# Output projection and feed-forward of a gated attention layer joined into one stage, by pairs of row tiles

**Trace summary.** One profiled execution on the slowest core, in us unless ns is written; L12 is line 12 of the kernel. 1 busy time (PEld: TensorE's weight loads), 2 busy tenths in 40 slices (PEclk: granted clock), 3 DMA queues, 4 the chain that ended last, 5 costly groups with the idle time before them and its releaser, 6 DMA issues. The chain is left out here.

```text
span 1972.1 us, 36355 instructions
## 1 busy us (share of the span) xinstructions
PE 1644.1 (83%) x14206; PEld 837.6 (42%) x14220; DVE 1807.1 (92%) x2501; ACT 1396.1 (71%) x1326; POOL 1342.9 (68%) x1194
## 2 busy tenths in 40 slices
PE   8799999688888888888888888888888877735646
PEld 4445555234444444444444444444444433313323
DVE  7699999799999999999999999999999947568887
ACT  4434444488888888888888888888888833597771
POOL 0022222199999999999999999999999974044440
PEclk9899999789999999999999999999999988867778
DMA  6624444476776776777786777776777751000001
GB/s 214 221 78 147 133 150 137 115 133 118 143 146 125 142 142 119 148 139 127 143 137 128 146 129 134 144 129 133 146 130 134 117 171 43 6 0 6 17 22 43
DMA packets 608556, 233.34 MB, mean 118 GB/s; under 512 B 540928, under 2 KB 575744, under 8 KB 608000
## 3 DMA queue, kind: packets, MB, share of 16 engines
q1 hardware_dynamic: 607136, 228.13, 55.9%
q0 software_dynamic: 576, 1.57, 0.2%
q10 hardware_dynamic: 672, 1.31, 0.2%
HBM read 68.68 MB, written 27.26 MB: 49 GB/s over the span
## 5 line engine op out<-in xcount | busy, mean ns | idle before, releaser
L795 DVE TENSOR_SCALAR_CACHE_REDUCE att_scaled<-att_scores,layer_nsq 128x1536 f32<-128x1536 f32 (+1 forms) x768 | 1199.5, 1641 | 11.6 <-PE att_scores L767 11.3
L859 ACT ACTIVATE att_pairs<-att_scaled,att_bias_row 128x4096 uint8<-128x4096 f32 x256 | 950.3, 3712 | 185.7 <-POOL att_bias_row L807 143.9
L815 POOL CAST att_probsT<-att_pairsT 128x2048 bf16<-128x2048 uint8 x512 | 954.8, 1894 | 31.7 <-DMA att_pairsT<-att_pairs 18.6
L767 PE MATMUL att_scores<-first_k_head,first_q_head 96*128 96x512 bf16 x1024 | 295.2, 393 | 75.7 <-DVE att_scaled L795 62.9
L767 PE MATMUL att_scores<-att_k_head,att_q_head 96*128 96x512 bf16 x1024 | 286.3, 382 | 65.1 <-DVE att_scaled L795 58.7
L778 PEld LDWEIGHTS att_ps_o<-att_v_head,att_probsT 128*128 128x128 bf16 x8192 | 243.0, 96 | 62.4 <-POOL att_probsT L815 1.6
L778 PE MATMUL att_ps_o<-att_v_head,att_probsT 128*128 128x32 bf16 x8192 | 244.9, 176 | 1.1 <-POOL att_probsT L815 1.1
L754 PE MATMUL att_ps_o<-first_k_head,first_q_head 96*128 96x512 bf16 x768 | 208.9, 382 | 4.5 <-ACT layer_o_sum L851 4.4
L754 PE MATMUL att_ps_o<-att_k_head,att_q_head 96*128 96x512 bf16 x768 | 207.6, 379 | 1.3 <-ACT layer_o_sum L851 1.3
L767 PEld LDWEIGHTS att_scores<-first_k_head,first_q_head 96*128 96x128 bf16 x1024 | 80.0, 98 | 221.3 <-DVE att_scaled L795 155.0
L767 PEld LDWEIGHTS att_scores<-att_k_head,att_q_head 96*128 96x128 bf16 x1024 | 78.9, 97 | 200.9 <-DVE att_scaled L795 143.1
(11 more groups left out here) (155 smaller groups left out, 1914.5 us busy)
## 6 DMA issues: line engine op xcount, KB each, us to landing
k_parts<-kv_k_stage SPq DMA_DIRECT2D x16, 768.0 KB, 4.7
q_w_in<-in_L_ffn_w_dram SPq DMA_DIRECT2D x32, 256.0 KB, 2.9
kv_weights_ctx_in<-in_ctx_dram SPq DMA_DIRECT2D x32, 256.0 KB, 4.7
kv_weights_w_in<-in_L_ffn_w_dram SPq DMA_DIRECT2D x32, 256.0 KB, 3.1
v_raws<-kv_v_stage SPq DMA_DIRECT2D x16, 512.0 KB, 4.3
att_v_raw<-v_raws SPq DMA_DIRECT2D x32, 256.0 KB, 3.1
att_k_head<-k_parts SPq DMA_DIRECT2D x96, 64.0 KB, 2.7
first_k_head<-k_parts SPq DMA_DIRECT2D x84, 64.0 KB, 2.7
```

What stands on the lines that cost most here:

```text
L767: last = pe.matmul(buffer[:, x:x + 512], q_head[slot][:, at:at + P], k_head[slot][:, STARTS[j] + x:STARTS[j] + x + 512], start=True, stop= ...
L795: dve.tensor_scalar(scaled[u][:, STARTS[j]:STARTS[j] + WIDTHS[j]], scores[(g * NCH + j) % 2][:, 0:WIDTHS[j]], kept["nsq"][:, g:g + 1], Non ...
L815: pool.tensor_copy(probsT[g % C_BUFS][:, parity * HALF:(parity + 1) * HALF, :].rearrange("p k q -> p (k q)"), turned.rearrange("p (n two) ...
L859: act.activation(pairs[g % R_BUFS][:, :].bitcast(U8).rearrange("p (c two) -> p two c", two=2), scaled[u][:, :].rearrange("p (two c) -> p t ...
```

**Timings so far.**

| | us |
|---|---|
| median of 3 executions | 1969.79 (1969.7 to 1977.13) |
| the profiled execution | 1973.93 |
| its span | 1972.1 |

**Reference program.**

```python
# attention: out = probabilities @ v, 2048 rows x 512 (its quantisation is left out here)
x = x + tanh(g_xattn) * (out @ Wp + bp)

def act_quant(x):       # one step per row
    scale = 127.0 / clip(max(abs(x)), 1e-05)
    return clip(round(x * scale), -128.0, 127.0) / scale

def bitlinear158(x, w, b):          # weights are -1, 0 or 1 times one step
    return einsum('bsd,od->bso', act_quant(rms_norm(x)), weight_quant(w)) + b

h = silu(bitlinear158(_layernorm(x), w1, b1))     # 512 -> 2048
h = gelu(h)                                       # exact
h = layer_norm(h, ln_g, ln_b)
x = x + tanh(g_ffn) * bitlinear158(h, w2, b2)     # 2048 -> 512
```

**Change tried.** mix and feed_forward become one stage, finish, of eleven rounds over eight pairs of tiles. Round r projects pair r, quantises it and turns its integers; takes pair r-1 through the first product, SiLU, GELU and the deviation; norms, quantises and turns pair r-2; and takes pair r-3 through the second product.

- The first bias is added in TensorE's accumulation: GpSimd splits b1 into three bfloat16 parts in project_keys_values, and for each row the inverse of its step into three as well; one matmul of nine rows per 512 columns adds their products. ScalarE then reads the sum from PSUM, 1,024 columns at a time, with the step as the scale of its SiLU.
- The second norm is two VectorE passes over 2,048 values in place, (h - mean) * ln_g and then * rstd + ln_b. Before it was one pass on ScalarE, one on GpSimd and one on VectorE.
- The quantised rows of the second product are turned by the DMA crossbar (dma_start_transpose) and used in float16 with the constant 1536 still in them; a matmul with the column sums of w2 takes it away. The turns on TensorE and the copies by VectorE out of PSUM go.
- bn_stats and bn_aggr give the first norm's mean and variance, GpSimd raises to the power -0.5 in place of ScalarE's square roots, the value steps are multiplied into Wp, and the gates and the second bias are folded in before the sums.
- Wp, its bias and the gates are loaded at the end of attend.

The diff, cut to its core (the two stages that go are shown above):

```diff
@@ project_keys_values, GpSimd, at its start
+                    pool.dma_start(b1_rest[:, 0, :], flat).then_inc(b1_loaded, 16)
+                    pool.wait_ge(b1_loaded, 16)
...
+                    pool.wait_ge(b1_math, 5)
+                    for a in range(3):
+                        pool.dma_start(t["b1_rows"].rearrange("(a b) (p f) -> p a b f", b=3, p=P)[:, a, :, :], b1_parts[:, :, :]).then_inc(b1_stored, 16)
@@ attend, SyncE, in the loop over the units
+                    n = g - (UNITS - QT)
+                    if 0 <= n < len(next_loads):
+                        buffer, source, sem = next_loads[n]
+                        sp.dma_start(buffer, source).then_inc(sem, 16)
@@ mix and feed_forward go; finish, after its buffers: SyncE
+                for i in range(X_BUFS):
+                    load_x(i)
+                sp.dma_start(b1_rows[:, :], t["b1_rows"]).then_inc(rows_loaded, 16)
+                sp.dma_start(b2[:, :], t["L0_ffn_b2"].partition_broadcast(P)).then_inc(rows_loaded, 16)
+                sp.dma_start(ln_g[:, :], t["L0_ffn_ln_g"].partition_broadcast(P)).then_inc(rows_loaded, 16)
+                sp.dma_start(ln_b[:, :], t["L0_ffn_ln_b"].partition_broadcast(P)).then_inc(rows_loaded, 16)
+                for r in range(PAIRS + 3):
+                    load_x(2 * r + 4)
+                    for i in pair_of(r - 2):
+                        sp.wait_ge(upped_2_ready, i + 1)
+                        after(sp, out_ready, i - T_BUFS + 1)
+                        sp.dma_start_transpose(turned[i % T_BUFS][:, :, :], upped_2[i % 2][:, :]).then_inc(ints_2_turned[i % T_BUFS], 16)
+                    load_x(2 * r + 5)
...
@@ finish, TensorE
+                def project(i):
+                    if i == 0:
+                        pe.wait_ge(wp_ready, 1)
+                    pe.wait_ge(out_kept, i + 1)
+                    after(pe, x_ready, i)
+                    for k in range(CT):
+                        last = pe.matmul(ps_p[:, :], outT[i % 2][:, k, :], wp[:, k, :], start=(k == 0), stop=(k == CT - 1))
...
+                def first_product(i):
+                    pe.wait_ge(ints_kept, i + 1)
...
+                    for half in range(HALVES):
+                        after(pe, silu_ready, HALVES * (i - 1) + half + 1)
+                        for j in range(half * HALF, (half + 1) * HALF, C):
+                            bank = ps_h[half][:, j - half * HALF:j - half * HALF + C]
+                            for k in range(CT):
+                                pe.matmul(bank, ints_1[i % 2][:, k, :], kept["w1T"][:, k, j:j + C], start=(k == 0), stop=False)
+                            last = pe.matmul(bank, inv_T[i % 2][:, :], b1_rows[:, j:j + C], start=False, stop=True)
+                        last.then_inc(h_ready, 1)
...
+                def second_product(i):
+                    pe.wait_ge(sum_math, 3)
+                    pe.wait_ge(ints_2_turned[i % T_BUFS], 16 * (i // T_BUFS + 1))
+                    after(pe, result_ready, i)
+                    pe.matmul(ps_o[:, :], less[:, :], sum_parts[:, :], start=True, stop=False)
+                    for k in range(IT):
+                        last = pe.matmul(ps_o[:, :], turned[i % T_BUFS][:, k, :], kept["w2T"][:, k, :], start=False, stop=(k == IT - 1))
+                    last.then_inc(out_ready, 1)
+
+                for r in range(PAIRS + 3):
+                    mixed, fed, done = pair_of(r), pair_of(r - 1), pair_of(r - 3)
+                    for i in range(2):
+                        if mixed:
+                            turn_out(mixed[i])
+                        if fed:
+                            first_product(fed[i])
+                        if mixed:
+                            project(mixed[i])
+                    if r == 0:
+                        sum_weights()
+                    for i in done:
                         second_product(i)
@@ finish, ScalarE
+                def silu(i):
+                    after(act, upped_2_ready, i - R_BUFS + 1)
+                    for half in range(HALVES):
+                        act.wait_ge(h_ready, HALVES * i + half + 1)
+                        act.activation(rows[i % R_BUFS][:, half * HALF:(half + 1) * HALF], ps_h[half][:, :], ACT.Silu,
+                                       scale=step_1[:, i:i + 1]).then_inc(silu_ready, 1)
...
+                for r in range(PAIRS + 3):
+                    mixed, fed, normed = pair_of(r), pair_of(r - 1), pair_of(r - 2)
+                    if mixed:
+                        keep_out(mixed[0])
+                    if fed:
+                        silu(fed[0])
+                    for i in normed:
+                        square(i)
+                    if mixed:
+                        keep_out(mixed[1])
+                        centre(mixed[0])
+                    if fed:
+                        silu(fed[1])
+                    for i in fed:
+                        gelu(i)
+                    if fed:
+                        deviate(fed[0])
+                    if mixed:
+                        centre(mixed[1])
+                    if fed:
+                        deviate(fed[1])
+                    for i in mixed:
+                        keep_ints(i)
 
@@ finish, GpSimd
+                add_bias(0)
+                add_bias(1)
...
+                for r in range(PAIRS + 2):
+                    mixed, fed, normed = pair_of(r), pair_of(r - 1), pair_of(r - 2)
+                    if mixed:
+                        negate_mean(mixed[0])
+                        if r + 1 < PAIRS:
+                            scale_out(2 * r + 2)
+                            add_bias(2 * r + 2)
+                    if normed:
+                        invert_rms(r - 2)
+                    for i in fed:
+                        mean(i)
+                    if mixed:
+                        negate_mean(mixed[1])
+                        invert_sd(r)
+                        if r + 1 < PAIRS:
+                            scale_out(2 * r + 3)
+                            add_bias(2 * r + 3)
+                        split_inverse(r)
+                        for i in mixed:
+                            add_bias_2(i)
+                    if fed:
+                        invert_dev(r - 1)
 
@@ finish, VectorE
+                def add_mixed(i):
+                    dve.wait_ge(xb_ready, i + 1)
+                    dve.wait_ge(proj_ready, i + 1)
+                    dve.scalar_tensor_tensor(slot(i), ps_p[:, :], gate_tanh[:, 0:1], x_in[i % X_BUFS][:, :],
+                                             ALU.mult, ALU.add).then_inc(x_ready, 1)
...
+                def normalise(i):
+                    row = rows[i % R_BUFS][:, :]
+                    dve.wait_ge(dev_ready, i + 1)
+                    dve.scalar_tensor_tensor(row, row, mean_neg[:, i:i + 1], ln_g[:, :], ALU.add, ALU.mult).then_inc(u_ready, 1)
+                    dve.wait_ge(rstd_2_ready, i // 2 + 1)
+                    dve.wait_ge(u_ready, i + 1)
+                    dve.scalar_tensor_tensor(row, row, rstd_2[:, i:i + 1], ln_b[:, :], ALU.mult, ALU.add).then_inc(y_ready, 1)
...
+                for r in range(PAIRS + 3):
+                    mixed, normed, done = pair_of(r), pair_of(r - 2), pair_of(r - 3)
+                    for i in normed:
+                        if i == 0:
+                            dve.wait_ge(rows_loaded, 64)
+                        normalise(i)
+                    if mixed:
+                        add_mixed(mixed[0])
+                    for i in normed:
+                        largest_2(i)
+                    if normed:
+                        step_second(r - 2)
+                    for i in normed:
+                        quantise_second(i)
+                    if mixed:
+                        add_mixed(mixed[1])
+                        largest(mixed[0])
+                    if done:
+                        result(done[0])
+                    if mixed:
+                        largest(mixed[1])
+                        step_first(r)
+                        for i in mixed:
+                            quantise_first(i)
+                    if done:
+                        result(done[1])
```

More of the change, by code:

```diff
@@ L534, in _ @@
                 pe.wait_ge(v_math, 4)
-                for row, bank in ((2, ps_v), (1, ps_k)):
-                    for k in range(CT):
-                        last = pe.transpose(bank[:, k * P:(k + 1) * P], v_col[:, row, k:k + 1].to_broadcast([P, P]), kept["ident32"][:, :])
+                for k in range(CT):
+                    last = pe.transpose(ps_v[:, k * P:(k + 1) * P], v_col[:, 2, k:k + 1].to_broadcast([P, P]), kept["ident32"][:, :])
                 last.then_inc(scales_turned, 1)
@@ L861, in _, with finish @@
                                        bias=bias_row[:, u:u + 1], scale=-1.0, accum_out=den[:, g:g + 1]).then_inc(pairs_ready, 1)
-def mix(nc, t, kept, o_sum, den, ints_T, step_1, next_loads):
+def finish(nc, t, kept, o_sum, den, wp, bp, gates, early_loaded):
```

(162 more changed lines are left out.)

561 lines of the change are left out of this document (185 added, 376 removed).

**Predicted.** TensorE (29 us) and VectorE (27) were to bound a full round almost equally, 32.5 us with handovers; six rounds at 195 us plus ends of 48 and 57 gave 300 for 373, hence 1897 us, range 1868 to 1930.

**Effect.** The kernel now needs 3.4% less time.

| | us |
|---|---|
| median before, beside it | 1972.64 (1969.7 to 1977.13, 4 executions) |
| median after | 1904.41 (1901.73 to 1906.14, 4 executions) |
| ratio, 95% interval | 0.9657 (0.9637 to 0.9677) |
| span of the profiled execution | 1899.9, granted clock 0.969 |

The account below looks back on a forecast made before the run.

Parts of the forecast that it names:

- That no engine bounds the old stages, since they take turns, and that this is what the change removes: Old joined stages, 1599.3 to 1972.1 us (373 us): ScalarE and VectorE take turns, each four-tile round opening with the other idle.
- That TensorE and VectorE bound the new round almost equally, TensorE at 29 us and VectorE at 27: Full new round: TensorE about 29 us with the turns, VectorE about 27, ScalarE about 23.
- VectorE's sum: VectorE in a full round: four passes, two maxima, two quantisations and some 8 us of small tiles, about 27 us.
- That the handovers cost a few us more, 32.5 us a full round and 195 for six: Full new rounds: handing over centred tile, step, turned integers and rstd makes 32.5 us a round, 195 for six.
- That the ends cost 48 and 57 us: New stage's ends: two opening rounds, the first waiting for loads, about 48 us; three closing ones about 57.
- the sum of 300 us: Whole new stage: six full rounds plus opening and closing rounds, 300 us in place of 373, so 73 less.
- The way to the other side, TensorE at its lower clock in every round: New rounds: TensorE's 29 us become 45, the stage 400 us, the kernel 1997 us; chance of slower 0.02.

**Why the prediction was right, and where its parts were off.**

The main cause: the projection was taken into the rounds of the feed-forward, where TensorE was busy 63% of the time. Before, mix took 100.7 us and the feed-forward 272 us, 28.9 us a pair in its full rounds. Joined, a full round takes 29.7 us a pair with the projection in it, and the stage 303.6 us. That is 69 us of stage time, and 68 us of the kernel's. With the same new operations, but all pairs projected before the first is fed on, the kernel took 2017.2 us, 113 us more and above the kernel before; its projecting part took 181 us (the old mix 101), at 22.5 us a pair in its middle rounds with no engine busy for more than 57%.

The lighter operations are what makes room for it. In the kernel before, VectorE had 24.8 us of work a pair in a full feed-forward round (49.66 / 2) and 8.8 in mix (70.35 / 8), 33.6 us together; in the new round it has 25.5. The old operations, joined, would be held at some 33.6 us a pair (an estimate, not a run).

How the 69 us divide can only be estimated. With the stages apart the feed-forward took 234 us against 272, so the lighter operations and the order by pairs are worth some 38 us there; with the old mix of 101 us beside it that is 335 us (a sum of two measured parts, not a run), and joining brings it to 304. So about half each. But the two need each other: with the bias pass alone given back to VectorE, the joined stage lost 22 of the 68 us, for a round then took 33.7 us with VectorE busy 95%. What the norm in two VectorE passes is worth by itself was not tried, nor what VectorE saves by not copying turned integers out of PSUM.

Point by point:

- **That no engine bounds the old stages, since they take turns, and that this is what the change removes.** Right in the first half. In a full old round of 57.8 us VectorE was busy 86%, ScalarE 77% and TensorE 63%, and the first product alone waited 34.1 us in all, nearly all for VectorE. It waits 0.4 us now. But a full round is no shorter a pair than before, 29.66 against 28.9 us, and VectorE is busy 86% of it as before. What went is mix as a stage by itself, into rounds that had TensorE idle 37% of the time.
- **That TensorE and VectorE bound the new round almost equally, TensorE at 29 us and VectorE at 27.** Right in the order of the two; the sizes were 1.5 to 2 us too high. TensorE was busy 27.1 us a round, and its order takes 29.66; its matmuls, sized at 0.26 us from rows at a mean clock of 0.78, took 0.24 (0.97 / 4) at the full clock. Sixteen more turns a tile, 1.8 us a round, lengthened the round by 1.2 us. With half of the projection left out it stayed at 29.6 us: VectorE's 25.5 us, and a wait of both engines for each other over the one bank of the second product, made longer by a lower clock, come to nearly the same. VectorE's sum was about 1.5 us too high, because the quantisation of 2,048 values, sized at 2.3 us from rows in which GpSimd's long passes ran beside it, took 1.28.
- **That the handovers cost a few us more, 32.5 us a full round and 195 for six.** Wrong in size. The six rounds took 183 us (1649.5 to 1832.1 us), the first two 31.0 and 33.5 and the other four 29.1 to 29.7. Only five of them are full; the first has no second product. In the last four the pairs are independent enough: each engine's order gives it another pair to work on while one is handed over, and TensorE's waits are 0.50 us at the end of a round and twice 0.9 to 1.0 inside it. In the second a handover did cost: TensorE, with no second product to fill the time before, waited 10.9 us, at the end of it for the parts of the inverse step. GpSimd had them ready 0.1 us before TensorE went on, and one of its operations for them, on two values a row, took 2.18 us beside a VectorE pass (0.20 in the next round).
- **That the ends cost 48 and 57 us.** Too low: 53 and 68. In the closing rounds the waits that a full round hides are bare. The chain of waits after 1832 us begins with

```profile
1833.59 4.50 POOL layer_o_sum L1244 x2
...
1838.44 0.72 POOL finish_rstd L1254
...
1839.19 2.35 DVE finish_rows L1351
```

  that is, GpSimd's second bias ahead of rstd, and later a second product of 5.99 us (3.56 in the full rounds) at a granted clock of 0.57. The two errors, 12 us too much and 16 us too little, cancel in the sum of 300 us, which was measured at 303.6; that the total came so near is luck in this part.
- **The way to the other side, TensorE at its lower clock in every round.** It did not come in four of the six rounds: the clock was 1.00 there, with no wait of TensorE over 1.01 us. In the two before them it came in part, behind TensorE's waits of 8.9 and 10.9 us: the clock was 0.83 and 0.85 over these rounds. It was near in the others as well. With half of the projection left out, and rstd ahead of the second bias, TensorE waited 2.4 us in a round and the clock was 0.70 in the mean over the 5.5 us behind it, which gave back 1.5 us of the 3.6 us taken away.

**What to carry to other kernels.**

Look for a stage whose full rounds leave one engine a third idle, and for a neighbour stage that is a latency chain; put the chain's work of another tile into those rounds, and count each engine's work in the joined round, for here that sum came nearer (29 us for TensorE, 29.66 measured) than the sum with an allowance for handovers (32.5). Make room first on the engine that the join would overfill, if need be by a dearer form on another one: the bias as nine-row matmuls cost TensorE 2.6 us a round and saved a bound of 33.7. Before taking work off the busiest engine, check what is next and how it is coupled: two products through one PSUM bank tied TensorE to VectorE's order, the longer wait lowered TensorE's clock, and 3.6 us less work a round left the round as long as it was. And before you take a duration from a trace, look at the clock granted in that stretch.

**What the runs showed of the hardware.**

- GpSimd's operation on two values a row took 0.19 us alone and 2.12 us while VectorE ran a pass with two SBUF tensors (2.3 us by itself, 2.75 us here); its 512-value bias addition took 1.27 us alone, and two of them 4.50 us beside such a pass and 6.51 us beside three, with VectorE's pass in turn at up to 3.36 us. The Trainium skill, page "GPSIMD Engine Reference", section "1. Specifications", has the SBUF interfaces shared with VectorE, with contention where VectorE's instruction has two SBUF inputs; by that rule these rows agree. So a small operation at a handover can cost as much as the long pass beside it.
- VectorE's quantisation from float32 to float16 took 2,389 ns in the old full round and 1,284 ns in the new stage, with the same shapes, where no long GpSimd pass ran beside it. The old kernel shows both within one group: two took 1.24 us each ahead of GpSimd's gain passes, the next one 5.27 us beside them.

```profile
1785.89 2.48 DVE L1311 TENSOR_SCALAR ffn_upped<-ffn_act_out,ffn_row 128x2048 f16<-128x2048 f32 x2
...
1789.45 4.51 POOL L1269 TENSOR_TENSOR ffn_act_out<-ffn_act_out,layer_ln_g 128x2048 f32<-128x2048 f32 x1 [4.50 <-ACT ffn_act_out L1228]
1789.77 5.27 DVE L1311 TENSOR_SCALAR ffn_upped<-ffn_act_out,ffn_row 128x2048 f16<-128x2048 f32 x1
```
- Sixteen 128x128 float16 turns back to back on TensorE took 0.89 us at a granted clock of 1.00 and 1.90 us at 0.50. Both stand in the trace of the kernel before, without a wait between the turns; the 1.90 us came behind TensorE's waits of 11.5 to 29.2 us.
